# Expert tiles of a routed layer: products in the other order, table reads by fours, and routing work moved

**Trace summary.** One profiled execution on the slowest core, in us unless ns is written; L12 is line 12 of the kernel. 1 busy time (PEld: TensorE's weight loads), 2 busy tenths in 40 slices (PEclk: granted clock), 3 DMA queues, 4 the chain that ended last, 5 costly groups with the idle time before them and its releaser, 6 DMA issues.

```text
span 504.2 us, 11805 instructions
## 1 busy us (share of the span) xinstructions
PE 420.1 (83%) x3475; PEld 314.4 (62%) x3475; DVE 351.6 (70%) x1156; ACT 270.2 (54%) x890; POOL 204.4 (41%) x388
## 2 busy tenths in 40 slices
PE   2768867556799978758999899688999999998997
PEld 1424334243467756625666566578898889987787
DVE  5289999985388858445444765589888867787673
ACT  0399999994456624404333333238475675766521
POOL 4333354420044416754572562344546343314410
PEclk9987999958799979869999999989999999999999
DMA  6997456201000000112332331100000000000011
GB/s 138 238 329 217 137 170 185 52 1 33 4 5 6 5 4 18 38 58 85 95 96 86 94 91 53 44 21 12 23 12 11 2 1 1 3 0 2 1 42 43
DMA packets 54592, 30.92 MB, mean 61 GB/s; under 512 B 10236, under 2 KB 52102, under 8 KB 54534
## 3 DMA queue, kind: packets, MB, share of 16 engines
q1 hardware_dynamic: 49830, 24.82, 17.5%
q0 software_dynamic: 2048, 4.20, 2.7%
q10 hardware_dynamic: 2656, 1.18, 0.9%
HBM read 14.45 MB, written 15.73 MB: 60 GB/s over the span
## 4 chain that ended last, share of the span: by engine, by line
PE 54%; ACT 20%; DVE 11%; issue 9%; DMA 2%; SPq 2%; POOL 1%; POOLq 0%; DVEq 0%; ACTq 0%
PE psum L1773 8%; ACT wa L644 8%; PE psum L1529 7%; PE psum L1714 6%; ACT work L750 6%; PE psum L1811 5%; PE psum L1831 4%; PE psum L1820 3%; PE psum L1697 3%; PE psum L1790 3%; PE psum L1852 2%; PE psum L1899 2%; ACT work L769 2%; PE psum L1582 2%; PE psum L1864 1%
## 5 line engine op out<-in xcount | busy, mean ns | idle before, releaser
L644 ACT ACTIVATE wa<-psum,negmax 128x120 f32<-128x120 f32 x256 | 68.3, 442 | 2.0 <-DVE negmax L1052 1.8
L750 ACT ACTIVATE work<-work,d 128x120 f32<-128x120 f32 x128 | 48.7, 385 | 13.1 <-DVE d L1454 13.1
L715 ACT ACTIVATE c_area<-psum 128x256 f32<-128x256 f32 x46 | 17.6, 383 | 67.7 <-PE psum L1773 67.7
L1773 PE MATMUL psum<-upT,c_area 128*128 x92 | 52.4, 652 | 0.0
L1393 DVE TENSOR_TENSOR c_area<-psum,c_area 128x256 f32<-128x256 f32 x46 | 19.5, 423 | 40.4 <-ACT c_area L715 39.3
L680 ACT ACTIVATE work<-psum 120x1024 f32<-120x1024 f32 x32 | 31.0, 1021 | 30.9 <-PE psum L1702 30.9
L824 POOL TENSOR_TENSOR wa<-kT,cst 128x960 f32<-128x960 f32 x16 | 28.6, 1789 | 46.2 <-ACT kT L623 43.5
L1582 PE MATMUL psum<-wa 64*128 64x480 f32 x128 | 37.8, 674 | 10.6 <-issue 7.4
L1065 DVE BATCH_NORM_STATS2 scored<-wa 128x6 f32<-128x240 f32 x128 | 43.3, 402 | 3.8 <-issue 3.1
L1529 PEld LDWEIGHTS psum<-cst,c_area 128*128 128x128 f32 x154 | 22.8, 149 | 35.3 <-issue 25.0
L1529 PE MATMUL psum<-cst,c_area 128*128 128x128 f32 x154 | 36.2, 286 | 7.2 <-DVE c_area L1387 4.3
(11 more groups left out here) (280 smaller groups left out, 1076.7 us busy)
## 6 DMA issues: line engine op xcount, KB each, us to landing
by_expert<-work SPq DMA_DIRECT2D x12, 768.0 KB, 4.4
c_area<-by_expert SPq DMA_DIRECT2D x46, 64.0 KB, 1.8
by_expert<-c_area SPq DMA_DIRECT2D x46, 64.0 KB, 1.6
x<-in_x_dram ACTq DMA_DIRECT2D x4, 256.0 KB, 5.4
work<-in_L_ffn_w_down_dram SPq DMA_DIRECT2D x1, 1024.0 KB
wa<-mscratch SPq DMA_DIRECT2D x64, 2.0 KB
out_dram<-wa SPq DMA_DIRECT2D x8, 128.0 KB, 1.8
wa<-in_ctx_dram SPq DMA_DIRECT2D x16, 60.0 KB, 1.9
```

The costliest lines, as they stand in the source:

```text
L644: e = nc.scalar.activation(prob[:, z, head, :], psum[:, score_bank(b, half) + h // 4, (h % 4) * LK:(h % 4 + 1) * LK], ACT.Exp, bias=negmax ...
L750: e = nc.scalar.activation(e1[:, z, h, :], s1[:, z, h, :], ACT.Exp, bias=d8[:, z, 3, h:h + 1], accum_out=d8[:, z, 4, h:h + 1])
L1773: nc.tensor.matmul(psum[:, n % 2, :], ct_xT[:, n % 2, :], w, start=True, stop=True).then_inc(ct_up, 1)
```

**Starting point.**

| | us |
|---|---|
| time, median of 3 | 505.34 (505.15 to 506.01) |
| the profiled execution's own time | 506.08 |
| its span in the profile | 504.2 |
| TensorE busy with matmuls | 420.1 (83%) |
| VectorE busy | 351.6 (70%) |
| ScalarE busy | 270.2 (54%) |
| GpSimd busy | 204.4 (41%) |

**Task.**

```python
scores = (xn @ w_router.T).astype(jnp.float32)
scores_topk, idx = jax.lax.top_k(scores, TOP_K)
weights = jax.nn.softmax(scores_topk, axis=-1)
...
up = moe_linear(xf, ids, w_up)          # row i gets W[ids[i]]: 128 -> 512
u, gate = jnp.split(up, 2, axis=-1)
h = u * jax.nn.silu(gate)
down = moe_linear(h, ids, w_down)       # 256 -> 128
...
out = jnp.sum(down * weights[..., None].astype(down.dtype), axis=-2)
return out + skip
```

**Modification.** The rows of a hidden product come out of TensorE already turned: ScalarE copies the tile's expert weights (128x512) to a buffer, and TensorE holds them, in four parts, against the turned rows. The two turns of the hidden halves go, and ScalarE's copy of them; the pipeline is one step shorter. The copy of the result moves from VectorE to ScalarE. Table entries are read four at a time without a run-time check of their bounds. The 14 first scatters are spread over five steps of b, from one step earlier. The first table is made behind b's pipeline; the second part's ranks (TensorE) and rows (VectorE), a bias product and the pieces of the second table are placed between the first tiles.

```diff
@@ -268,7 +270,8 @@
             return c_area[:, at:at + shape[0] * shape[1]].rearrange("p (z c) -> p z c", z=shape[0])
 
         ct_x, ct_xT, ct_silu, ct_h = c_part(0, (RING_C, D)), c_part(512, (2, P)), c_part(768, (2, HID0)), c_part(1280, (2, HID0))
-        ct_hT, ct_y = c_part(1792, (2, HID0)), c_part(2304, (RING_C, D))
+        ct_y = c_part(2304, (RING_C, D))
+        ct_w = area(0, 1024).rearrange("p (z c) -> p z c", z=2)
         y_rows = c_part(2816, (2 * RING_C, D)).rearrange("p (r j) d -> p r j d", j=2)
         W_RC = 1024
         rc_width = cols["upto"][1] - cols["tri"][0]
@@ -394,6 +397,20 @@
 
         N_FIRST, N_W, N_LATE = 13, 15, 8 + NB
         block = ctx.enter_context(nc.Block())
+
+
+        def read_four(eng, column, n, top):
+
+            h = int(n >= PARTS[1].first_tile)
+            i = n - PARTS[h].first_tile
+            if i % 4:
+                return {}
+            if i == 0:
+                eng.wait_ge(k_tab, h + 1)
+            _, values = nc.values_load_multi_w_load_instructions(tile_tab[0:1, h, column, i:min(i + 4, PARTS[h].tiles)],
+                                                                 engines=[eng.engine], min_val=0, max_val=top,
+                                                                 skip_runtime_bounds_check_because=BOUNDED)
+            return {n + j: value for j, value in enumerate(values)}
 
 
         @block.sync
@@ -494,16 +511,13 @@
             tile_rows = {}
 
             def load_tile(n):
-                h = int(n >= PARTS[1].first_tile)
-                i = n - PARTS[h].first_tile
-                if i == 0:
-                    sp.wait_ge(k_tab, h + 1)
-                    sp.wait_ge(scattered[h], 16 * PARTS[h].slots)
+                tile_rows.update(read_four(sp, 1, n, ROWS - P))
+                for h in range(2):
+                    if n == PARTS[h].first_tile:
+                        sp.wait_ge(scattered[h], 16 * PARTS[h].slots)
                 if n >= RING_C:
                     sp.wait_ge(ct_xt, n - RING_C + 1)
-                row = sp.value_load(tile_tab[0:1, h, 1, i:i + 1], min_val=0, max_val=ROWS - P)
-                tile_rows[n] = row
-                sp.dma_start(ct_x[:, n % RING_C, :], by_expert[bass.ds(row, P), :]).then_inc(ld_ct[n % RING_C], 16)
+                sp.dma_start(ct_x[:, n % RING_C, :], by_expert[bass.ds(tile_rows[n], P), :]).then_inc(ld_ct[n % RING_C], 16)
 
             def store_tile(n):
                 sp.wait_ge(ct_ye, n + 1)
@@ -585,7 +599,9 @@
         ROUTED = NB // 2
         BIAS0, L1_SUMS, BIAS1, L1_DONE = 1, 2, 3, 5
         ROUTE_B, ROUND_TILE, C_FIRST = PART0.seqs + 6, 4, PART0.tiles + 7
-        TABLE_TILE = 6
+        TABLE_PIECES = 5
+        SCATTERS = {ROUTE_B + 1: range(2), ROUTE_B + 2: range(2, 5), ROUTE_B + 3: range(5, 9), ROUTE_B + 4: range(9, 11),
+                    ROUTE_B + 5: range(11, PARTS[0].slots)}
 
         def tile_pipeline(stages, lag=5):
 
@@ -710,15 +726,25 @@
             software_pipeline(act, [(7, tail_scores("b")), (1, b_softmax(0)), (1, b_softmax(1)), (6, tail_evict("b")),
                                     (7, lambda b, z: weight_copies(nc.scalar, act, DRAIN_GROUPS.get(b + 6, ())))], peel=NB)
 
+            staged = {}
+
+            def ct_weights(n):
+                staged.update(read_four(act, 0, n, NE - 1))
+                e = staged.pop(n)
+                if n >= 2:
+                    act.wait_ge(ct_up, n - 1)
+                nc.scalar.copy(ct_w[:, n % 2, :], upT[:, bass.ds(e * UP_TILES, UP_TILES), :].rearrange("p t c -> p (t c)")
+                               ).then_inc(ct_we, 1)
+
             def ct_gate(n):
                 act.wait_ge(ct_up, n + 1)
                 nc.scalar.activation(ct_silu[:, n % 2, :], psum[:, n % 2, HID0:2 * HID0], ACT.Silu).then_inc(ct_si, 1)
 
-            def ct_hidden(n):
-                act.wait_ge(ct_ht, n + 1)
-                if n >= 2:
-                    act.wait_ge(ct_dn, n - 1)
-                nc.scalar.copy(ct_hT[:, n % 2, :], psum[:, 3, 0:HID0]).then_inc(ct_he, 1)
+            def ct_result(n):
+                act.wait_ge(ct_dn, n + 1)
+                if n >= RING_C:
+                    act.wait_ge(st_ct[n % RING_C], 16 * (n // RING_C))
+                nc.scalar.copy(ct_y[:, n % RING_C, :], psum[:, 4, 0:D]).then_inc(ct_ye, 1)
 
             def ct_halves(n):
                 if n == ROUND_TILE:
@@ -893,14 +919,10 @@
                 nc.gpsimd.tensor_tensor(ew_t[:, 0, of], euler[:, 0:PARTS[h].seqs], rt[:, 0, of], ALU.pow).then_inc(k_exp, 1)
 
             def b_scatter(b, z):
-                at = b - (ROUTE_B + 2 - 3)
-                if 0 <= at and at * 2 < PARTS[0].slots:
-                    for i in range(2 * at, 2 * at + 2):
-                        scatter(0, i)
+                for i in SCATTERS.get(b + 3, ()):
+                    scatter(0, i)
 
             software_pipeline(pool, [(0, b_stage), (3, tail_rstd("b")), (3, b_scatter)], peel=NB)
-            for i in range(2 * (NB - (ROUTE_B + 2 - 3)), PARTS[0].slots):
-                scatter(0, i)
             weight_exp(0)
             for i in range(PARTS[1].slots):
                 pool.wait_ge(ct_xt, 1 + i)
@@ -1253,34 +1265,40 @@
-            def tile_table(h):
+            def tile_table(h, piece):
...
+                if piece == 0:
...
+                elif piece == 1:
...
+                elif piece == 2:
...
+                elif piece == 3:
...
+                elif piece == 4:
...
@@ -1302,18 +1320,14 @@
                 if b == ROUTE_B + 1:
                     place_rows(0)
 
-            def b_table(b, z):
-                if b == NB - 1:
-                    tile_table(0)
-
             software_pipeline(dve, [(0, b_expand), (5, tail_norm("b")), (5, tail_rms),
                                     (3, b_residual), (3, tail_stats("b", b_x1)), (2, add_bias(0, b_xb)), (2, b_recip),
-                                    (3, tail_aggr("b")), (2, b_norm), (0, b_route),
-                                    (2, b_table)], peel=NB)
-
-            attention_weights()
+                                    (3, tail_aggr("b")), (2, b_norm), (0, b_route)], peel=NB)
+
+            nc.vector.tensor_tensor(bqk[:, :], bqk1[:, 0], bqk1[:, 1], ALU.mult).then_inc(l1_dve, 1)
+            for piece in range(TABLE_PIECES):
+                tile_table(0, piece)
             pick_experts(1)
-            place_rows(1)
 
             r_done, r_after = counted(r_dve)
 
@@ -1377,8 +1391,17 @@
                                         own[:, at, :].unsqueeze(2).to_broadcast([P, SEQS, LQ]), ALU.mult).then_inc(e_gm, 1)
 
             def ct_route(n):
-                if n == TABLE_TILE:
-                    tile_table(1)
+                if n == 0:
+                    dve.wait_ge(l1_pe, L1_SUMS)
+                    nc.vector.tensor_copy(ubias[:, :], psum[:, 5, 2 * H1:3 * H1]).then_inc(l1_dve, 1)
+                    nc.vector.tensor_copy(bout1[:, :], psum[0:1, 5, 256:256 + D]).then_inc(l1_dve, 1)
+                elif n == 1:
+                    place_rows(1)
+                elif n == 3:
+                    dve.wait_ge(l1_pe, BIAS1)
+                    nc.vector.tensor_copy(bias_rows[:, 0, :], psum[:, 5, 384:384 + D]).then_inc(l1_dve, 1)
+                elif n - 4 in range(TABLE_PIECES):
+                    tile_table(1, n - 4)
 
             def ct_turned(n):
                 dve.wait_ge(ct_xt, n + 1)
@@ -1389,15 +1412,9 @@
             def ct_product(n):
                 dve.wait_ge(ct_si, n + 1)
                 if n >= 2:
-                    dve.wait_ge(ct_ht, n - 1)
+                    dve.wait_ge(ct_dn, n - 1)
                 nc.vector.tensor_tensor(ct_h[:, n % 2, :], psum[:, n % 2, 0:HID0], ct_silu[:, n % 2, :], ALU.mult
                                         ).then_inc(ct_hm, 1)
-
-            def ct_result(n):
-                dve.wait_ge(ct_dn, n + 1)
-                if n >= RING_C:
-                    dve.wait_ge(st_ct[n % RING_C], 16 * (n // RING_C))
-                nc.vector.tensor_copy(ct_y[:, n % RING_C, :], psum[:, 4, 0:D]).then_inc(ct_ye, 1)
 
             def c_combine(b, z):
                 if b == PARTS[part_of(b)].first:
@@ -1420,7 +1437,7 @@
                         for stage in stages:
                             stage(b, b % 2)
 
-            tile_pipeline([(0, lambda n: ct_turned(n) if n < TILES else None), (1, ct_product), (3, ct_result), (0, ct_route),
+            tile_pipeline([(0, lambda n: ct_turned(n) if n < TILES else None), (1, ct_product), (0, ct_route),
                            (0, lambda n: c_tail(lambda late: c_step(n, late), 2))])
 
 
@@ -1751,15 +1770,9 @@
                                    (3, b_project), (2, b_output), (7, lambda b, z: b_weights(b + 7))], peel=NB)
             attention_weights()
             group_copied(pe, N_GROUPS - 1)
-            rank(1)
             tile_expert = {}
 
             def ct_turn(n):
-                h = int(n >= PARTS[1].first_tile)
```

(79 more changed lines are left out.)

**Effect.** New time over old: 0.9611, so faster.

The changed kernel takes 486.06 us (median of 8 runs, 484.35 to 487.4), the kernel before 505.46 us in the same sessions: a ratio of 0.9611, interval 0.9593 to 0.9629, or 19.4 us less.

A forecast was written before the change was run, and what follows sets the result against it. Bound by a chain: GpSimd scatters, SyncE's table read, 46 successive tiles on TensorE, then stage d. About 6 us from the start and 10 us from the tiles: 505.3 - 16 = 489 us, 8 in 10 between 480 and 498.

The forecast's parts named there:

- an earlier start of the tiles: Before the first tile's product: earlier scatters and reads by fours, less picks and ranks, gain about 6 us net.
- the tiles: From first product to stage d, 94.2 us before: plain steps, combining steps and one pipeline step less gain about 10 us.
- most of the 25.0 us of issue ahead of the turns' weight loads, which the checked reads cost: In the tile steps on TensorE: most of this 25.0 us idle time, put down to checked table reads, goes.
- The first product does not shrink: In each tile on TensorE: 1.1 us in two records before, 0.9 us in eight records after, no gain claimed.
- A plain step: A tile step that adds nothing into x: expected about 0.25 us shorter.
- The steps that combine: Tile steps held by VectorE, which loses a copy of about 0.3 us: 2 us gained in all.
- One pipeline step less: In the tile pipeline: one step fewer gives 2 us.
- Ranks and rows between the tiles: Between the tiles: they take back most of the gain from spreading the second table, about 4 us in one piece.
- The scatters: Ahead of the tiles: spread over b's steps and begun a step sooner, they should end some 7 us earlier.
- The picks and ranks ahead of the first product: The second part's picks and ranks, between first turn and first product, cost some 2 us.
- The way to be slower: In the tiles: ScalarE becomes the limit at 2.3 us a tile, kernel about 510 us; slower by over 0.2%: 0.05.
- Stages a, d and e: Stages outside the changed stretch: should not change.

**Why the prediction was right in its sum and wrong in some of its steps.**

The forecast was 489 us (480 to 498), as 6 us from an earlier start of the tiles and 10 us from the tiles. Measured were 486.06 us, with 5.0 us from the start, 15.5 us in the tiles (94.2 to 78.7 us) and 1.2 us behind them by the two traces, whose spans lie 21.7 us apart. The sum held within a range of 18 us, nearly as wide as the gain itself: the tiles gave half as much again as forecast, in part through a term that the sum left out, the clock.

**The main cause**, about half of the gain, is the other order of the products, which left each tile step to TensorE's two products and one turn. Put back alone in the changed kernel, the old products cost 9.4 us; made alone in the kernel before, the new ones gained 8.1 us. With the old products and all the rest of the change, the kernel was 10.1 us faster than before, so the rest is the other half: the routing work put back alone cost 6.0 us, the scatters put back alone 5.7 us; the reads put back alone cost 1.2 us, within the spread of the runs. The four costs make 22.3 us, more than the 19.4 of the whole: the parts do not simply add up. The scatters and the routing work, put back, each made the tiles start some 3 us later and at the lower clock.

**The step that failed** was "most of the 25.0 us of issue ahead of the turns' weight loads, which the checked reads cost". It put an idle time of TensorE's weight loader down to the reads because the row named no releaser. In the kernel before with nothing changed but the reads, 23.3 of these 25.0 us remained: in each step the weight loads of the two hidden turns stood 0.24 and 0.29 us, behind the 512-column product. With the new products and the old reads 5.2 us were left; with the old products and the new reads it was 20.2 us again. The idle went with the product order, not with the reads. Why the weight loads stand there is not shown; what is shown is that the gap stays when the reads go and goes when the order changes. The reads do cost something in the old order, where the step fell from 1.82 to 1.65 us with reads by fours, but elsewhere in the step.

**The first product does not shrink**: right. Eight records take 0.89 us where two took 0.86 to 1.06, and 368 records are busy for 49.5 us where 92 were for 52.4. The Trainium skill ("TensorE: Matmul & The Clock Gate", on what each phase of a matmul is for) says that one column of the streamed operand enters the array in each cycle; 4 x 128 columns and 512 columns in nearly equal time agree.

**A plain step**, one that adds no results into x, was to be 0.25 us shorter. It is 0.36 us shorter on average (34.49 against 27.61 us for 19 steps), 1.45 us where TensorE is never out of work. This term was too small. The new products alone took the step from 1.82 to 1.52 us; the reads by fours took the last 0.07.

**The steps that combine** were to give 2 us and gave 2.0: with VectorE rid of a copy, 14 steps take 28.03 us instead of 30.04, and with the old products put back 29.83. **One pipeline step less** was to give 2 us, and the stretch from the 42nd product to stage d is 2.8 us shorter.

**Ranks and rows between the tiles** were to take back most of what the split table gives. That was wrong: putting all of this routing work back where it stood cost 6.0 us. The ranks ahead of the tiles made TensorE wait 3.09 us, and the first tiles then ran at the lower clock, besides the 3.5 us for which the table in one piece held VectorE.

**The scatters** were to end 7 us sooner. Their data landed 4.8 us sooner, and the load behind it followed in 0.2 us instead of 2.2, close to the 1.5 us forecast. The picks and ranks ahead of the first product were to cost some 2 us; from the first turn to the first product it took 1.57 us instead of 0.48. The clock was not in the sum at all: with the scatters put back where they stood, TensorE idled for 6 us, the granted clock was 0.50, and the way from the first to the ninth product took 2.7 us longer. No term of the forecast had it, and that the move of the scatters kept TensorE busy up to the tiles was luck.

**The way to be slower**, ScalarE as the limit with 2.3 us a tile, did not come: its weight copy (622 ns), gate (384 ns) and result (266 ns) make 1.27 us of a 1.45 us step. But its mechanism was real: with the checked reads put back, ScalarE did set the step, at 1.52 us, idle for 0.38 us ahead of each weight copy.

**Stages a, d and e** were to stay as they were. From the start of d to the end the changed kernel's trace is 1.2 us shorter; why is not shown.

**What to carry to other kernels.**

A product whose output the next product needs turned can hold the other operand instead: here the streamed columns are as many as before, and the turns, their copies and a pipeline step go. Idle time that the profile marks as issue has no named cause; before pricing it, see which neighbour it stands behind, and take one suspect away alone. When one engine's step gets shorter, compare it with the engines and queues that feed it: with checked reads ScalarE held this step at 1.52 us, and SyncE with 1.59 us for each tile fell behind, which the reads by fours removed, for 1.2 us of the kernel.

**What the runs showed of the hardware that was not expected.**

A start of the tiles that is 3.1 us later, behind late scatters, cost 5.8 us by stage d: TensorE had idled for 6 us ahead of it, the granted clock was 0.50, and the first products took 1.71 and 2.00 us instead of 0.89 and 1.09. A checked register read made SyncE's load and store of a tile last 1.59 us instead of 1.00; four entries read at once, without a check, made it 1.31 us for one tile in four. On ScalarE a checked read took 0.38 us ahead of each weight copy. On TensorE and SyncE the same reads cost about 0.17 us of a step in the old order and did not show in the idle rows that seemed to be theirs.
